# The mixture of experts in quarters of 32 rows instead of halves of 64

**Profile.** How to read it: one execution, slowest core, us unless ns; L and a number is a source line. 1 busy time by engine, 2 the same in 40 slices (tenths; PEclk the granted TensorE clock), 3 DMA queues, 4 the chain that set the end, 5 groups by cost and what they waited for, 6 DMA issues and landing times. The chain is left out here.

```text
span 933.1 us, 16474 instructions
## 1 busy us (share of the span) xinstructions
PE 793.6 (85%) x5043; PEld 502.3 (54%) x5046; DVE 570.0 (61%) x1975; ACT 451.2 (48%) x1438; POOL 435.9 (47%) x395
## 2 busy tenths in 40 slices
PE   6799999976638998799999998995962799999963
PEld 4576666654524443455555554884751455555533
DVE  3666667874784776698888887332538343334445
ACT  2476667654741000688888886000431255545534
POOL 4355546450633665466666664001611466565630
PEclk9879999997977999899999999998875699999986
DMA  9300000000002766200000000601657122222215
GB/s 329 152 1 2 1 2 1 1 1 1 1 0 56 176 159 163 91 1 1 2 1 1 1 2 1 270 1 63 230 154 202 40 70 72 72 69 69 64 51 181
DMA packets 33254, 64.39 MB, mean 69 GB/s; under 512 B 7104, under 2 KB 21836, under 8 KB 32304
## 3 DMA queue, kind: packets, MB, share of 16 engines
q1 hardware_dynamic: 20960, 41.67, 13.8%
q0 software_dynamic: 5664, 13.00, 4.5%
q10 hardware_dynamic: 6544, 8.67, 3.6%
HBM read 42.32 MB, written 10.89 MB: 57 GB/s over the span
## 5 line engine op out<-in xcount | busy, mean ns | idle before, releaser
L285 POOL TENSOR_TENSOR a_Pr<-a_Pr,a_rd 128x1024 f32<-128x1024 f32 x64 | 121.2, 1893 | 68.0 <-DVE a_rd L226 67.8
L258 ACT ACTIVATE a_Pr<-a_Sm,a_nm 128x257 f32<-128x257 f32 x256 | 127.4, 500 | 34.1 <-DVE a_nm L210 33.3
L210 DVE CUSTOM_DVE_ANT_0 a_Sm<-a_psS,table,NSK 128x256 f32<-128x256 f32 x256 | 107.9, 477 | 1.8 <-PE a_psS L159 1.8
L787 ACT ACTIVATE l_Pr<-l_Sm,l_nm 128x128 f32<-128x128 f32 (+1 forms) x192 | 88.3, 461 | 36.2 <-DVE l_nm L690 22.1
L816 POOL TENSOR_TENSOR l_Pr<-l_Pr,l_rd 128x256 f32<-128x256 f32 (+1 forms) x80 | 81.9, 1041 | 49.7 <-DVE l_rd L704 49.5
L159 PE MATMUL a_psS<-room 64*128 64x256 f32 x512 | 74.2, 410 | 5.7 <-DVE a_nm L210 3.8
L1904 POOL DMA_INDIRECT pairs<-ex_y,ti_index x48 | 49.7, 1035 | 58.1 <-ACT ex_y L2030 54.8
L159 PEld LDWEIGHTS a_psS<-room 64*128 64x128 f32 x512 | 45.4, 190 | 57.8 <-issue 48.6
L2061 DVE TENSOR_TENSOR ex_a<-ex_psG,ex_sg 128x96 f32<-128x96 f32 x48 | 12.4, 258 | 99.9 <-ACT ex_sg L2018 99.9
L1361 PE MATMUL p_ps<-p_XT,W 128*128 128x512 f32 x160 | 72.4, 612 | 0.8 <-ACT p_XT L1374 0.8
L1391 DVE SCALAR_TENSOR_TENSOR p_T<-p_ps,BQK,table 128x512 f32<-128x512 f32 x80 | 56.3, 746 | 26.5 <-PE p_ps L1361 26.5
(11 more groups left out here) (307 smaller groups left out, 1848.6 us busy)
## 6 DMA issues: line engine op xcount, KB each, us to landing
room<-p_E SPq DMA_DIRECT2D x96, 64.0 KB, 2.0
room<-p_E ACTq DMA_DIRECT2D x96, 64.0 KB, 2.0
room<-in_w_in SPq DMA_DIRECT2D x1, 6144.0 KB, 17.3
room<-in_c_in SPq DMA_DIRECT2D x1, 4096.0 KB, 14.2
room<-pairs SPq DMA_DIRECT2D x8, 512.0 KB, 9.1
W<-in_w SPq DMA_DIRECT2D x1, 3072.0 KB, 13.1
room<-in_w_out SPq DMA_DIRECT2D x1, 3072.0 KB, 19.6
W<-in_wo SPq DMA_DIRECT2D x1, 2048.0 KB, 8.6
```

What stands on the lines that cost most here:

```text
L210: nc.vector.tensor_tensor_reduce(out=Sm[:, t % 2, n, 0:S], in0=psS[:, 2 * (t % 2) + n // 2, n % 2, :], in1=mask[:, n % 2, :], scale=-scale ...
L258: nc.scalar.activation(Pr[:, t % 4, n, :], src, ACT.Exp, bias=nm[:, t % 2, n:n + 1], scale=scale if mask is None else -1.0, accum_out=den[ ...
L285: pool.tensor_tensor(p, p, rd[:, t % 2, :].unsqueeze(2).to_broadcast([P, 4, S]), ALU.mult).then_inc(normed, 1)
L787: nc.scalar.activation(Pr[:, t % 4, n, 0:n_keys], Sm[:, t % 2, n, 0:n_keys], ACT.Exp, bias=nm[:, t % 2, n:n + 1], scale=-1.0, accum_out=de ...
```

**Old kernel.**

| what | value |
|---|---|
| median of 3 runs | 936.94 us (933.29 to 937.23) |
| profiled execution, its own time | 934.89 us |
| its span in the trace | 933.1 us |
| busy over the span | TensorE 793.6 us, VectorE 570.0, ScalarE 451.2, GpSimd 435.9 |
| first gather of the mixture | at 730.66 us |

**Task.**

```python
def _routing(x2d, gate_w):
    logits = x2d @ gate_w.T
    rw = jax.nn.softmax(logits, axis=-1)
    _, sel = jax.lax.top_k(jax.nn.sigmoid(logits), TOP_K)     # TOP_K = 4
    w = jnp.take_along_axis(rw, sel, axis=-1)
    return w / w.sum(axis=-1, keepdims=True), sel

def _moe(x2d, Wg, Wu, Wd, cw):
    g = jnp.einsum('th,ehi->eti', x2d, Wg)
    u = jnp.einsum('th,ehi->eti', x2d, Wu)
    a = jax.nn.silu(g) * u * cw.T[:, :, None]
    return jnp.einsum('eti,eih->th', a, Wd)

cw_large = jnp.zeros((T, 32)).at[rows, sel].add(w)
cw_small = jnp.zeros((T, 16)).at[rows, sel // 2].add(w)
out = _moe(x, Wg, Wu, Wd, cw_large) + 0.05 * _moe(x, cWg, cWu, cWd, cw_small)
x = layernorm(x + out)
```

**Modification.** Pairs are padded to multiples of 32. A tile then holds four quarters of 32 rows, each with an expert of its own, and 40 tiles hold every case. Each matmul of 64 columns of stationary operand becomes two of 32. The first quarter reads its weights in place; the other three read copies. Per tile ScalarE copies `w_in` three times (before: once) and `w_out` once, VectorE copies `c_in` three times and `c_out` three times (before: once each), and GpSimd, which copied none, copies `w_out` twice, behind the scatter. The new buffers for `w_out` lie in the space of `CT`, which is no longer needed then, and `picked` in that of `w_in`. In `route` the tables have 40 tiles in place of 48, and the owners of 160 quarters are found in two rows of 80.

```diff
-HALF = P // 2
-NTILE = (TOPK * NT * P + NE * (HALF - 1)) // P + 1
-NHALF = 2 * NTILE
+Q = P // 4
+NTILE = (TOPK * NT * P + NE * (Q - 1)) // P + 1
+NQ = 4 * NTILE
...
-            link(nc.vector.tensor_scalar(over[:, :], end[0:NHALF, :], c["pairs"][0:NHALF, 0:1], None, ALU.is_lt))
...
+            link(nc.vector.tensor_tensor(over[:, :, :], end[0:NQ // 2, :].unsqueeze(1).to_broadcast([NQ // 2, 2, NE]),
+                                         c["quarter"][0:NQ // 2, :].unsqueeze(2).to_broadcast([NQ // 2, 2, NE]),
+                                         ALU.is_lt))
...
+        w_in = st.sb("ex_w_in", [P, 2, 3, KD, 2 * INTER])
+        c_in = st.sb("ex_c_in", [P, 2, 3, KD, 2 * CINTER])
+        w_out = CT.rearrange("p b k d -> p (b k d)")[:, 0:6 * D].rearrange("p (s n d) -> p s n d", s=2, d=D)
+        c_out = st.sb("ex_c_out", [P, 2, 3, D])
...
         @block.gpsimd
...
+                j = lagging(k, LAG - 2)
+                if j is not None:
+                    if j == 0:
+                        pool.wait_ge(loads["w_out"], 16)
+                    need(pool, s["downed"], j - 1)
+                    for q in (2, 3):
+                        e = owner_of(owners, mybir.EngineType.Pool, tiles.owner, NE, k=j, q=q)
+                        pool.tensor_copy(w_out[0:INTER, j % 2, q - 1, :],
+                                         W.w_out[0:INTER, bass.ds(e, 1), :].rearrange("p a n -> p (a n)")
+                                         ).then_inc(s["w_out_pool"], 1)
...
         @block.tensor
...
-                    pe.wait_ge(s["w_in"], j + 1)
+                    pe.wait_ge(s["w_in"], 3 * j + 3)
                     for kk in range(KD):
-                        nc.tensor.matmul(psG[0:HALF, j % 2, 0:2 * INTER], xt[:, j % 2, kk, 0:HALF],
-                                         W.w_in[:, bass.ds(e * KD + kk, 1), :].rearrange("p a n -> p (a n)"),
-                                         start=(kk == 0), stop=(kk == KD - 1))
-                        nc.tensor.matmul(psG[HALF:P, j % 2, 0:2 * INTER], xt[:, j % 2, kk, HALF:P],
-                                         w_in[:, j % 2, kk, :], start=(kk == 0), stop=(kk == KD - 1))
+                        for q in range(4):
+                            mine = slice(q * Q, (q + 1) * Q)
+                            w = (W.w_in[:, bass.ds(e * KD + kk, 1), :].rearrange("p a n -> p (a n)") if q == 0
+                                 else w_in[:, j % 2, q - 1, kk, :])
+                            nc.tensor.matmul(psG[mine, j % 2, 0:2 * INTER], xt[:, j % 2, kk, mine], w,
+                                             start=(kk == 0), stop=(kk == KD - 1), skip_group_check=True)
...
         @block.scalar
...
-                    nc.scalar.activation(w_in[:, k % 2],
-                                         W.w_in[:, bass.ds(held[k] * KD, KD), :], ACT.Copy).then_inc(s["w_in"], 1)
+                    for n in range(3):
+                        nc.scalar.activation(w_in[:, k % 2, n], W.w_in[:, bass.ds(held[k][n] * KD, KD), :],
+                                             ACT.Copy).then_inc(s["w_in"], 1)
...
         @block.vector
...
-                    nc.vector.tensor_copy(c_in[:, k % 2],
-                                          W.c_in[:, bass.ds(held[k] * KD, KD), :]).then_inc(s["c_in"], 1)
+                    for n in range(3):
+                        nc.vector.tensor_copy(c_in[:, k % 2, n],
+                                              W.c_in[:, bass.ds(held[k][n] * KD, KD), :]).then_inc(s["c_in"], 1)
...
-                    nc.vector.tensor_copy(c_out[:, j % 2, :],
-                                          W.c_out[:, bass.ds(held.pop(j), 1), :].rearrange("p a n -> p (a n)")
-                                          ).then_inc(s["c_out"], 1)
+                    for n in range(3):
+                        nc.vector.tensor_copy(c_out[:, j % 2, n, :],
+                                              W.c_out[:, bass.ds(held[j][n], 1), :].rearrange("p a n -> p (a n)")
+                                              ).then_inc(s["c_out"], 1)
```

More of the change, by code:

```diff
@@ L1651, in route @@
         empty = st.sb("ro_empty", [P, NTILE])
-        over = st.sb("ro_over", [NHALF, NE])
-        owner = st.sb("ro_owner", [NHALF, 2])
+        over = st.sb("ro_over", [NQ // 2, 2, NE])
+        owner = st.sb("ro_owner", [NQ // 2, 2, 2])
         psR = st.ps("ro_psR", [P, 512])
@@ L1679, in _ @@
             for n in range(2):
-                last = nc.tensor.matmul(psN[0:1, (n + 1) * P:(n + 1) * P + NHALF], owner[:, n:n + 1],
-                                        c["ident"][0:NHALF, 0:NHALF], start=True, stop=True)
+                for j in range(2):
+                    at = P + (2 * n + j) * (NQ // 2)
+                    last = nc.tensor.matmul(psN[0:1, at:at + NQ // 2], owner[:, n, j:j + 1],
+                                            c["ident"][0:NQ // 2, 0:NQ // 2], start=True, stop=True)
             last.then_inc(s["rowed"], 1)
@@ L1732, in _ @@
             dve.wait_ge(s["ranked"], 1)
-            link(nc.vector.tensor_scalar(full[:, :], psN[:, 0:NE], 1.0 / HALF, (HALF - 1) / (2.0 * HALF), ALU.mult,
+            link(nc.vector.tensor_scalar(full[:, :], psN[:, 0:NE], 1.0 / Q, (Q - 1) / (2.0 * Q), ALU.mult,
                                          ALU.add))
@@ L1745, in _ @@
             link(nc.vector.tensor_tensor(first[:, :], end, full[:, :], ALU.subtract))
-            link(nc.vector.tensor_scalar(first[:, :], first[:, :], float(HALF), None, ALU.mult))
+            link(nc.vector.tensor_scalar(first[:, :], first[:, :], float(Q), None, ALU.mult))
             link(nc.vector.tensor_tensor(slot[:, :, :], psR[:, 0:NT * NE].rearrange("p (t e) -> p t e", t=NT),
@@ L1751, in _ @@
             link(nc.vector.tensor_reduce(pos[:, :], picked.rearrange("p k t e -> p (k t) e"), AX.X, ALU.add))
-            link(nc.vector.tensor_scalar(over[:, :], end[0:NHALF, :], c["pairs"][0:NHALF, 0:1], None, ALU.is_lt))
-            nc.vector.tensor_reduce(owner[:, 1:2], over.rearrange("p (c g) -> p c g", g=2)[:, :, 1], AX.X, ALU.add)
-            nc.vector.tensor_reduce(owner[:, 0:1], over[:, :], AX.X, ALU.add).then_inc(s["owned"], 1)
+            link(nc.vector.tensor_tensor(over[:, :, :], end[0:NQ // 2, :].unsqueeze(1).to_broadcast([NQ // 2, 2, NE]),
+                                         c["quarter"][0:NQ // 2, :].unsqueeze(2).to_broadcast([NQ // 2, 2, NE]),
+                                         ALU.is_lt))
+            nc.vector.tensor_reduce(owner[:, 1, :], over.rearrange("p j (c g) -> p j c g", g=2)[:, :, :, 1], AX.X,
+                                    ALU.add)
+            nc.vector.tensor_reduce(owner[:, 0, :], over[:, :, :], AX.X, ALU.add).then_inc(s["owned"], 1)
             link(nc.vector.tensor_scalar(tile[:, :], pos[:, :], 1.0 / P, -(P - 1) / (2.0 * P), ALU.mult, ALU.add))
@@ L1770, in _ @@
             dve.wait_ge(s["rowed"], 1)
-            nc.vector.tensor_scalar(tiles.owner[:, :], psN[0:1, P:P + NHALF], NE - 1.0, None, ALU.min)
-            nc.vector.tensor_scalar(tiles.chunk[:, :], psN[0:1, 2 * P:2 * P + NHALF], NC - 1.0, None,
-                                    ALU.min)
+            for n, (table, most) in enumerate(((tiles.owner, NE - 1.0), (tiles.chunk, NC - 1.0))):
+                nc.vector.tensor_scalar(
+                    table.rearrange("p (h j k) -> p h j k", h=2, j=2),
+                    psN[0:1, P + n * NQ:P + (n + 1) * NQ].rearrange("p (j k h) -> p h j k", j=2, h=2),
+                    most, None, ALU.min)
             dve.wait_ge(s["ordered"], 1)
@@ L1821, in __init__ @@
     def __init__(self, st):
-        self.owner = st.sb("ti_owner", [1, NHALF], mybir.dt.int32)
-        self.chunk = st.sb("ti_chunk", [1, NHALF], mybir.dt.int32)
+        self.owner = st.sb("ti_owner", [1, NQ], mybir.dt.int32)
+        self.chunk = st.sb("ti_chunk", [1, NQ], mybir.dt.int32)
         self.index = st.sb("ti_index", [P, NTILE, 2], U32)
@@ L1831, in take, with experts @@
         self.sel = spare[:, 3 * n:(3 + TOPK) * n].rearrange("p (k t e) -> p k t e", k=TOPK, t=NT)
-def experts(nc, c, X, tiles, W, rows, in_rows, pairs, out, loads):
+def experts(nc, c, X, CT, tiles, W, rows, in_rows, pairs, out, loads):
     with ExitStack() as stack:
@@ L1846, in experts @@
         y = st.sb("ex_y", [P, 4, D])
[L1847 to L1851, removed]
+        w_in = st.sb("ex_w_in", [P, 2, 3, KD, 2 * INTER])
+        c_in = st.sb("ex_c_in", [P, 2, 3, KD, 2 * CINTER])
+        w_out = CT.rearrange("p b k d -> p (b k d)")[:, 0:6 * D].rearrange("p (s n d) -> p s n d", s=2, d=D)
+        c_out = st.sb("ex_c_out", [P, 2, 3, D])
+        picked = w_in.rearrange("p s n k i -> p (s n k i)")[:, 0:TOPK * NT * NE].rearrange(
+            "p (k t e) -> p k t e", k=TOPK, t=NT)
         G, Z = W.sums()
@@ L1864, in experts @@
             "padded",
-            "w_in", "c_in", "w_out", "c_out",
+            "w_in", "c_in", "w_out", "w_out_pool", "c_out",
```

(74 more changed lines are left out.)

**Outcome.** Change in run time: -2.9%.

| what | before | after |
|---|---|---|
| median of 4 runs | 936.72 us (933.29 to 937.23) | 909.08 us (908.41 to 910.35) |
| ratio to before | | 0.9714, 95% interval 0.9689 to 0.974 |
| span of the profiled execution | 933.1 us | 907.2 us |
| first gather of the mixture starts | 730.7 us | 731.9 us |
| last scatter of the mixture starts | 903.1 us | 878.9 us |

So 25.4 of the 25.9 us between the two spans lie in the stream of tiles. The other two differences, 1.2 us later at the start and 1.7 us shorter at the end, cancel to half a microsecond; the start of the routing was already 1.9 us later, in code that the change does not touch (702.36 against 700.43 us for ScalarE's last operations before it), and the routing itself got 0.7 us shorter.

A forecast was written before the change was run, and what follows sets the result against it. TensorE was taken to set the pace, a tile starting every 3.42 us over 48 tiles, some 164 us. With 40 tiles at 3.5 us, 140 us, the saving was 24 us: 913 us, range 904 to 930.

The forecast's parts named there:

- eight tiles fewer: Mixture's stream of tiles: TensorE sets the pace at 3.42 us per tile, so eight fewer save 8 x 3.42 = 27 us.
- Four quarters take what two halves took: Matmuls of a mixture tile: four quarters of 32 columns run abreast, so matmul work per 3.42 us tile need not grow.
- The copies fit beside TensorE: Per tile in the stream: ScalarE 2.8 us, VectorE at most 3.1, GpSimd about 3.1, all just under TensorE.
- some tiles will wait, and I put the mean tile at 3.5 us: Stream of tiles: little slack beside TensorE, so 40 x 3.5 = 140 us, a saving of 24 us.
- The way to slower: Stream: VectorE's copies stretch GpSimd's tile to 4.6 us, above break-even 4.1; kernel about 956 us; slower given 0.09.
- Routing and start: Before the stream: narrower routing tables may give back a microsecond; a longer start with more table reads and copies may take it.

**Why the prediction was right, point by point.**

The kernel went from 936.72 to 909.08 us, ratio 0.9714 (0.9689 to 0.974); forecast were 913 us and a range of 904 to 930.

- **The main cause: eight tiles fewer, at a pace that TensorE sets and that did not change.** The prediction took 8 x 3.42 = 27 us off the path. With 48 tiles of quarters the kernel took 938.44 us, ratio 1.0043: the gain was gone, though every other part of the change was in. With 40 tiles of halves, which hold every pair of this input but not of every input, it took 907.79 us, ratio 0.9702: the whole gain was there without the quarters. In the trace the way from the first tile's first step to the last tile's got 28.0 us shorter, and the end of the stream took 2.6 us of that back.
- **Four quarters take what two halves took: right.** The argument was layer 0, where eight matmul instructions with 32 stationary columns span 0.64 us. In the mixture the four quarters start within 0.02 us and the next four follow 0.16 us later, as the two halves did before. A tile takes 3.39 us in seven of eight steps and 3.44 in the mean, before 3.42. The Trainium skill, "TensorE: Matmul & The Clock Gate", section "Part 3: Packing small matmuls — row/col tiling", says that matmuls whose outputs start at different multiples of 32 partitions of PSUM run at the same time; the trace agrees, with the 0.02 us from the first to the last of the four starts.
- **The copies fit beside TensorE: right.** Forecast per tile were 2.8 us for ScalarE, at most 3.1 for VectorE and about 3.1 for GpSimd. Busy time in 40 us of stream, times 3.44 / 40, gives 2.5, 2.9 and 3.0. With GpSimd's copies taken out (a kernel that leaves out part of the computation) VectorE was busy 6.4 us less and GpSimd 9.3 less in those 40 us, and the tiles stayed 3.39 us apart. The copies of the other two engines were taken out only with the quarters themselves, by the 40 tiles of halves, which stand 3.42 us apart.
- **The mis-sized term: "some tiles will wait, and I put the mean tile at 3.5 us".** In the stream the trace shows no tile that waits for a copy. The mean is 3.44 us, made of 3.39 and one step in eight of 3.82, at which TensorE reads eight owners. That the read is what costs the 0.43 us is inferred from its place alone: no run took it out, and the kernel before read eight owners twice as often without such a step. The 0.06 us too many make 2.4 of the 4 us by which the forecast lay high; the rest is within the spread of the kernel before (933.29 to 937.23 us).
- **What it did not see: the end of the stream.** Copies were counted per tile, not by their place in GpSimd's order. The last tile's copies stand behind a scatter that waits for a result; TensorE stood 1.88 us and went on with the granted clock at 0.51, its lower level of 1.2 GHz, against 1.00 before that wait. The two copies themselves took 1.38 us there, in place of 0.81, beside a product of VectorE; that the product stretched them was not tested. From the last tile's first step to the last scatter it takes 13.4 us, before 10.8. With 48 tiles of quarters, where the clock did not fall behind the same wait, it takes 12.6, and without GpSimd's copies 10.6. So those copies explain the 2.6 us, and the 0.8 us between 13.4 and 12.6 came with the lower clock.
- **The way to slower: a contention that existed, but the other way round.** The fear was that VectorE's copies would stretch GpSimd's work to 4.6 us per tile. GpSimd came to 3.0 us, and its gathers went from 1,039 to 1,099 ns in the mean. VectorE was stretched more: its copy of 256 columns took 419 ns in place of 283, and 284 again without GpSimd's copies. VectorE had room for it, at 33.99 us busy of 40.
- **Routing and start: half right.** Its narrower tables were to give a microsecond, and a longer start to take it back. They gave 0.7 us (from the start of ScalarE's last operations before the routing to the index table: 29.16 to 28.46 us). The longer start does not show: from the first gather to the first tile's first step it takes 2.9 us before and after.

Open: why a tile without the owners' read is 0.03 us shorter than before, why TensorE stands 0.35 us before every eighth tile, why the clock fell behind the last wait with 40 tiles of quarters and not with 48, and why the part behind the last scatter was 1.7 us shorter in this trace.

**What to carry to other kernels.**

Where one engine is busy all the time, read the price of a unit of work as the distance between its starts, and look for fewer units: here eight tiles of padding were worth 8 x 3.4 us, and the added copies on three engines with idle time cost the stream some 0.02 us a tile (3.44 in place of 3.42). Add up the busy time per unit for each of those engines first, with the idle time as the budget. Then look at the drain: work that hides in the stream stands open behind the last unit, where its place in an engine's order decides; here that took back 2.6 of 28.0 us.

**What was not expected of the hardware.**

While GpSimd copies within SBUF, VectorE's copies within SBUF take longer. Timelines of VectorE and GpSimd, the kernel after; three copies of `c_out` early in the stream, while GpSimd is idle for 3.98 us, and later with two copies by GpSimd among them:

```profile
744.75 0.69 DVE L2100 COPY ex_c_out<-W 128x256 f32 x3
...
746.49 1.19 POOL L1914 DMA_INDIRECT pairs<-ex_y,ti_index  x1 [3.98 <-ACT ex_y L2058]
...
799.78 1.19 DVE L2100 COPY ex_c_out<-W 128x256 f32 x3
800.00 0.81 POOL L1925 COPY CT<-room 96x256 f32 x2
```

Three copies take 0.69 us alone and 1.19 us beside 0.81 us of GpSimd copies. With GpSimd's copies taken out a copy of `c_out` is back from 419 to 284 ns in the mean, so they are the cause. The Trainium skill, "SBUF — State Buffer", section "Who interferes with whom", says that VectorE's fast mode for copies and GpSimd share a pair of ports, and that whoever comes second is fully blocked until the other's instruction ends. The trace agrees in direction: 0.50 us came on top of VectorE's time, less than the 0.81 us of GpSimd's copies. No run here tells such a block from another way of sharing.
